# Routing in five groups behind the next row maxima, and the upper half of the down additions on VectorE

## The diff under test

The eight groups of the routing become five, of 5, 4, 3, 2 and 2 tiles. In each iteration VectorE runs `masked_scores` of the next tile ahead of the routing steps. The table writes of the tiles of a group up to its fourth come in one iteration. VectorE adds the down product to X from the ninth tile on. Three more filler products stand ahead of the expert stage.

```diff
+    POOL_ADDS = 2 * GT
-    KEEP_X, KEEP_H, KEEP_E = (7, 8), (12, 20), 29
+    KEEP_X, KEEP_H, KEEP_E = (7, 8), (12, 20), 32
-    GROUPS = ((0, 3), (3, 6), (6, 9), (9, 11), (11, 12), (12, 13), (13, 15), (15, 16))
+    GROUPS = ((0, 5), (5, 9), (9, 12), (12, 14), (14, 16))
-    SUM_AT = [t1 + 4 if t1 < 9 else t1 + 3 for _, t1 in GROUPS]
+    SUM_AT = [t1 + 4 if t1 < 12 else t1 + 3 for _, t1 in GROUPS]
     RANK_AT = [a + 1 for a in SUM_AT]
...
 # GpSimd
-            for t in range(NT):
+            for t in range(POOL_ADDS):
                 pool.wait_ge(down_scaled, t + 1)
                 nc.gpsimd.tensor_tensor(X[:, t], tmp[:, t % 2], X[:, t], ALU.add).then_inc(x2_added, 1)
...
-            rstd(3, NT - GT, NT, 1e-5, rs2_ready)
+            for t in range(POOL_ADDS - GT, NT, GT):
+                rstd(3, t, t + GT, 1e-5, rs2_ready)
...
-                    if it == RANK_AT[GROUP_OF[t]] + (t - t0) // 3 and t > t0:
+                    if it == RANK_AT[GROUP_OF[t]] + (t - t0) // 4 and t > t0:
                         put(t)
...
 # VectorE
-                    dve.wait_ge(x2_added, t - 1)
+                    dve.wait_ge(x2_added, min(t - 1, POOL_ADDS))
...
+            def add_down(t):
+                dve.wait_ge(down_scaled, t + 1)
+                at["added", t] = mark(V.tensor_tensor(X[:, t], tmp[:, t % 2], X[:, t], ALU.add))
+
             def x2_stats(t):
-                dve.wait_ge(x2_added, t + 1)
+                if t < POOL_ADDS:
+                    dve.wait_ge(x2_added, t + 1)
+                else:
+                    wait_step(at["added", t])
...
-                if 0 <= t - 2 < NT:
+                if 0 <= t - 2 < POOL_ADDS:
                     x2_stats(t - 2)
+                if POOL_ADDS <= t - 1 < NT:
+                    x2_stats(t - 1)
+                if POOL_ADDS <= t < NT:
+                    add_down(t)
...
+                if 0 < it + 1 < NT:
+                    masked_scores(it + 1)
                 for g, (t0, t1) in enumerate(GROUPS):
                     if it == RANK_AT[g]:
                         slots(g)
                         weights(g)
                     ...
-                if 0 < it + 1 < NT:
-                    masked_scores(it + 1)
```

## The program it belongs to

```python
x = x + tanh(g_xattn[0]) * L0_xattn(layernorm(x), ctx, ctx, fside)
x = x + tanh(g_ffn[0]) * L0_ffn(layernorm(x))          # ends in h @ w_down.T: the "down product"
x = x + tanh(g_xattn[1]) * L1_xattn(layernorm(x), ctx, ctx, mask)   # the "second attention"
x = x + tanh(g_ffn[1]) * L1_ffn(layernorm(x))

def L1_ffn(xt):
    scores = xt @ gate_w                       # 8 scores a row
    ew, ei = top_k(scores, 2); ew = softmax(ew)
    wE = sum(ew[None] * (ei[None] == arange(8)[:, None, None]), -1)
    h = gelu(einsum('td,edf->etf', xt, w1) + b1)
    o = einsum('etf,efd->etd', h, w2) + b2
    return einsum('et,etd->td', wE, layernorm(xt + o) * ln_g + ln_b)
```

## The kernel as it stood

| what | value |
|---|---|
| median of three runs | 567.67 us |
| the profiled execution, its own time | 568.97 us |
| its span in the profile | 566.9 us |
| busy: PE, DVE, ACT, POOL | 421.7, 434.9, 365.5, 331.9 us |
| chain that ended last, by engine | DVE 51%, PE 16%, POOL 9%, ACT 7%, issue 10% |
| `DVE L1892 RECIPROCAL`, division of one tile | x16, mean 1755 ns |
| `POOL L665 DMA_INDIRECT`, the table writes | x32, mean 1002 ns |

### Profiler output for the unedited kernel

How to read it: one execution, slowest core, us unless ns; L and a number is a source line. 1 busy time by engine, 2 the same in 40 slices (tenths; PEclk the granted TensorE clock), 3 DMA queues, 4 the chain that set the end, 5 groups by cost and what they waited for, 6 DMA issues and landing times.

```text
span 566.9 us, 11608 instructions
## 1 busy us (share of the span) xinstructions
PE 421.7 (74%) x2952; PEld 331.1 (58%) x2952; DVE 434.9 (77%) x2033; ACT 365.5 (64%) x1056; POOL 331.9 (59%) x571
## 2 busy tenths in 40 slices
PE   3576575576852898678998888628999999999900
PEld 2354354454541333357887777415999999999800
DVE  6899999999987389866889998880556665566626
ACT  3675688676762698726998775323777777777600
POOL 7377767777764153554323665563477777777530
PEclk9996587767665899978999998758999999999965
DMA  9950110100000000019920000001132222222139
GB/s 244 238 144 19 44 37 20 38 20 20 1 1 1 1 0 2 0 37 369 384 76 21 21 21 21 20 12 39 40 77 76 67 76 66 77 75 72 51 127 345
DMA packets 49807, 42.50 MB, mean 75 GB/s; under 512 B 29288, under 2 KB 43280, under 8 KB 49360
## 3 DMA queue, kind: packets, MB, share of 16 engines
q1 hardware_dynamic: 44256, 29.40, 17.7%
q0 software_dynamic: 4768, 10.28, 5.8%
q10 hardware_dynamic: 720, 2.10, 0.9%
HBM read 32.07 MB, written 9.70 MB: 74 GB/s over the span
## 4 chain that ended last, share of the span: by engine, by line
DVE 51%; PE 16%; issue 10%; POOL 9%; ACT 7%; DVEq 3%; DMA 3%; SPq 0%; POOLq 0%; ACTq 0%
PE bank L721 13%; DVE R L1469 7%; DVE EPB L1475 6%; POOL rsx L706 4%; DVE wT L1964 3%; DVE oT L1892 3%; DVE o_t L1953 3%; DVE st L1977 2%; DVEq L1951 2%; ACT R L1306 2%; DMA WR<-result 2%; POOL rsx L705 2%; DVE tmp L1972 2%; PE bank L1019 2%; DVE EPB L1507 2%
## 5 line engine op out<-in xcount | busy, mean ns | idle before, releaser
L721 PEld LDWEIGHTS bank<-xT,EPB 128*128 128x128 f32 x624 | 75.6, 192 | 3.5 <-issue 1.5
L721 PE MATMUL bank<-xT,EPB 128*128 128x128 f32 x624 | 76.1, 275 | 1.1 <-ACT xT L1403 1.1
L721 PE MATMUL bank<-R,K 128*128 x312 | 73.6, 379 | 0.0
L721 PEld LDWEIGHTS bank<-R,K 128*128 128x128 f32 x312 | 56.3, 190 | 6.1
L1964 DVE SCALAR_TENSOR_TENSOR wT<-tmp,mvx,R 128x256 f32<-128x256 f32 x39 | 19.7, 506 | 43.9 <-POOL rsx L706 43.9
L1469 DVE MAX8 R<-EPB 128x8 f32<-128x32 f32 x512 | 51.9, 176 | 1.5 <-ACT EPB L1146 1.4
L714 POOL DMA_INDIRECT wT<-tokens,tab x39 | 41.5, 1064 | 15.7 <-DMA tab<-slot_table 8.3
L486 POOL TENSOR_SCALAR rs<-mv 128x1 f32<-128x1 f32 (+1 forms) x68 | 16.3, 240 | 54.8 <-DVE mv L1430 29.2
L699 POOL DMA_INDIRECT result<-wT,tab x39 | 40.2, 1030 | 12.2 <-issue 10.6
L1400 ACT ACTIVATE EPB<-WR 128x1024 f32 x39 | 42.0, 1078 | 6.5 <-DVE tile_r L1941 6.2
L487 POOL TENSOR_TENSOR rs<-rs,minus_half 128x1 f32<-128x1 f32 (+1 forms) x68 | 41.7, 613 | 5.7
(11 more groups left out here) (273 smaller groups left out, 1264.5 us busy)
## 6 DMA issues: line engine op xcount, KB each, us to landing
WR<-in_fside_Bx8xSxS_dram SPq DMA_DIRECT2D x16, 256.0 KB, 2.9
WR<-in_L_ffn_w_dram SPq DMA_DIRECT2D x2, 2048.0 KB, 12.3
R<-in_L_ffn_w_dram SPq DMA_DIRECT2D x2, 2048.0 KB, 21.8
X<-in_x_dram SPq DMA_DIRECT2D x4, 512.0 KB, 5.6
tokens<-XN SPq DMA_DIRECT2D x16, 128.0 KB
WR<-result SPq DMA_DIRECT2D x3, 512.0 KB, 7.2
WR<-result ACTq DMA_DIRECT2D x3, 512.0 KB, 7.6
out_dram<-X SPq DMA_DIRECT2D x3, 512.0 KB, 6.3
```

The source lines that it names most:

```text
L721: return nc.tensor.matmul(out, lhsT, rhs, start=start, stop=stop)
```

## Timing with the edit

Slower: a run takes 1.2% more time than it did.

The changed kernel takes 575.17 us (median of 4 runs, 573.09 to 575.96), beside 567.7 us before. The ratio is 1.0123, with a 95% interval of 1.0097 to 1.015. It is slower by about 7 us.

The account below looks back on a forecast made before the run. VectorE was taken to bound the second attention once routing starts. The terms, -3 + 1.5 + 4 + 0.5 = +3 us at most, were taken as +2 us for overlap: 569.7 us, range 563.5 to 574.

Parts of the forecast that it names:

- within 0.5%: Outcome for the whole kernel: time within 0.5% of the old one, chance 0.40, beside 0.24 for faster and 0.36 for slower.
- VectorE saves 3 us before the fourteenth tile is divided: Second attention's routing: fewer groups take some 4 us off VectorE, less where TensorE then bounds the iteration, so 3 us saved.
- Late deviations cost 1.5 us: After the first group: reciprocal deviations queue behind eight GpSimd writes, ScalarE waits ahead of its copies for TensorE, 1.5 us lost.
- The last write comes 38 us after the fourteenth division instead of 34, so 4 us are lost: Second group, end of loop: GpSimd's write burst ends later, and all writes must land before the gather, 4 us lost.
- The additions on VectorE cost 0.5 us: Down product: VectorE's eight additions fall mostly into its waits; two stand ahead of the first maxima, perhaps 0.5 us lost.
- The fillers cost nothing: Ahead of the expert stage: the extra filler products run while the gather is awaited and cost nothing.
- +3 us at most, cut to +2 because the terms overlap: Whole kernel: the terms sum to +3 us, taken as +2 since late deviations and writes partly overlap VectorE's own work.

## Afterwards

### Why the prediction was wrong on the size, and where

The prediction said 569.7 us, in a range of 563.5 to 574, and thought "within 0.5%" likeliest. Measured were 575.17 us, 1.2% slower and outside the range. The forecast time lay on the right side of the old one, and GpSimd was rightly named, but the sum missed by 5.5 us.

The main cause: each group's places in the table are now worked out behind the maxima of the next tile, some 2 us later in the iteration, and the groups are so coarse that GpSimd writes eight times in one iteration. Deviations and writes queue one behind the other on GpSimd, ScalarE and TensorE wait, and the second group's places come 95.1 us after the first division. Behind them GpSimd has 31.6 us of work without a pause, which ends 6.3 us later than its last write did before. With only the placing moved back ahead of the maxima the places came at 89.0 us and the first gather 5.3 us sooner, both counted from the first division, and the kernel took 571.3 us, 3.9 less than with the change. With the same five groups and 44 fillers in both, the order and additions of before gave 568.0 us and those of the change 573.3. From VectorE's timeline, the division of the fourteenth tile, the maxima and the second group's places, first of the kernel after and then with the placing put back:

```profile
352.25 1.76 DVE L1905 RECIPROCAL oT<-bank 128x256 f32<-128x256 f32 x1
354.38 0.68 DVE L1783 TENSOR_REDUCE nmax<-bank 128x8 f32<-128x512 f32 x1
357.38 0.17 DVE L1890 TENSOR_TENSOR pair<-pair,rt 128x4 f32<-128x4 f32 x1
```

```profile
346.77 1.76 DVE L1905 RECIPROCAL oT<-bank 128x256 f32<-128x256 f32 x1
349.99 0.17 DVE L1890 TENSOR_TENSOR pair<-pair,rt 128x4 f32<-128x4 f32 x1
350.07 0.69 DVE L1783 TENSOR_REDUCE nmax<-bank 128x8 f32<-128x512 f32 x1
```

The places stand 5.1 us behind the division in the first and 3.2 in the second. In all kernels with five groups and bursts of eight writes the last write starts 31 to 32 us behind them, so that whatever holds them up arrives at the gather.

Point by point, all in us of the profiled pair:

- *VectorE saves 3 us before the fourteenth tile is divided.* By the division of the eleventh tile 1.2 us were gained (63.5 after the first division, before 64.7), since iterations without routing are bounded by TensorE at 6.0 us. Even with five groups in the old order the gain at the fourteenth tile was 1.3. The term was more than twice too large.
- *Late deviations cost 1.5 us.* This is the step that failed most. From the eleventh to the fourteenth division the kernel after takes 26.5 us, before 22.4: 4.2 lost. The deviations were late as forecast, but ScalarE waited twice in a row, 3.6 and 4.3 us, and TensorE's clock fell behind the waits, which the prediction did not have at all. Of the 4.2 us, 2.4 are lost up to the products in which the clock is low, 1.2 in them, and 0.5 behind them.
- *The last write comes 38 us after the fourteenth division instead of 34, so 4 us are lost.* Measured 37.2 (352.25 to 389.44) and 34.3. The mechanism was right and the size nearly, 2.9.
- *The additions on VectorE cost 0.5 us.* From the first scaling of the down product to the first division it was 0.3 (35.63 us against 35.36).
- *The fillers cost nothing.* In the profiled pair that held. But they now start 3.6 us before the last write ends (385.88 and 389.44), where before both stood at 383.1 us, and run out 2.06 us before the rows land; with the groups alone the clock fell in that gap and the first products took 3.04 instead of 2.02 us.
- *+3 us at most, cut to +2 because the terms overlap.* The measured terms are -1.2, +4.2, +2.9, +0.3 and some 0.2 ahead of the down product: +6.4 us, where the last write is 6.3 later. They are measured as stretches that follow each other, and so add up; the cut for an overlap had no row behind it. On the sum as it stood, +3 us, it made the miss larger.

The fallen clock shows in TensorE's timeline. First the kernel after, then the changed kernel with the maxima back behind the routing, where ScalarE's first wait is 1.4 us, and then the kernel before, the same products of the same tile:

```profile
343.12 0.61 PE L723 MATMUL bank<-ctx_d,mask_i 64*128 64x512 bf16 x2 [1.18 <-issue]
343.50 1.94 PE L723 MATMUL bank<-K,qT 64*128 64x256 f32 x8
345.37 1.97 PE L1021 MATMUL bank<-ident,EPB 128*128 128x128 f32 x8
347.13 1.91 PE L723 MATMUL bank<-xT,wT 128*128 128x128 f32 x8
```

```profile
342.99 0.39 PE L723 MATMUL bank<-ctx_d,mask_i 64*128 64x512 bf16 x2 [1.19 <-issue]
343.21 1.04 PE L723 MATMUL bank<-K,qT 64*128 64x256 f32 x8
344.18 1.09 PE L1021 MATMUL bank<-ident,EPB 128*128 128x128 f32 x8
345.11 1.06 PE L723 MATMUL bank<-xT,wT 128*128 128x128 f32 x8
```

```profile
341.41 0.39 PE L721 MATMUL bank<-ctx_d,mask_i 64*128 64x512 bf16 x2
341.64 1.53 PE L721 MATMUL bank<-K,qT 64*128 64x256 f32 x8
343.10 1.97 PE L1019 MATMUL bank<-ident,EPB 128*128 128x128 f32 x8
344.86 1.33 PE L721 MATMUL bank<-xT,wT 128*128 128x128 f32 x8
```

Beside the second kernel, which runs them at full clock, each group takes nearly twice as long, and from the first of these lines to the next transposes (350.29 against 347.31) 2.85 us are lost. But the kernel before has a dip of the clock of its own here: from 341.41 to the same transposes at 347.34 it takes 5.9 us, the kernel after 7.2 and the second one 4.3. So of what the change lost against the kernel before, the clock has 1.2 us. With the placing put back, the wait of 4.3 us stayed, the one before it was 1.4 us, and the clock was full in the same products; that it fell because of the two long waits together is argued from these rows and not shown by a run of its own.

Why did the expected gain of fewer groups not show anywhere? With the five groups alone VectorE divides the last tile 2.9 us sooner (99.0 us after the first instead of 101.9), but the last write starts where it did (120.6 against 120.4). The gain went into GpSimd's queue: the same 32 writes, more of them left for the end. With 44 fillers on top that kernel took 568.0 us, the same as before.

On why a write holds GpSimd for so long: the Trainium skill, page "DMA: Bandwidth & Descriptors", section "SWDGE vs HWDGE vs iDMA", says that for DMAs issued from GpSimd software on one of its cores computes the descriptors. The trace shows each write occupying GpSimd for 0.96 us, which fits this; it does not show what GpSimd does in that time. The Trainium skill's page "Perfetto Trace Analysis", section "DMA Instruction — SWDGE (GPSIMD)", says that the end of such a row is the end of the descriptor work and not the landing of the data; here the last write's row is 0.96 us long and its data landed 2.14 us after its start.

What stays open: the median of the changed kernel lies 7.5 us above that before, the profiled pair only 5.9. With 44 fillers the changed kernel took 573.3 us, which would fit a clock that falls ahead of the experts in some executions, but the intervals overlap. With the placing put back the kernel still took 3 us more than the one before in the same session (568.2); its profile has 0.3 us of this ahead of the gather and 1.2 behind, where its fillers end 2.96 us before the rows land and the first products take 3.06 instead of 2.02 us, and the rest is not explained. Five groups with the new order but without the eight additions on VectorE were not run.

### What to carry to other kernels

Batching small steps on the engine that looks full also batches the work that they release on the next engine: follow that engine's queue in order, item by item, and see what stands behind the burst and who waits for it. Where terms follow each other on one chain, do not cut their sum for overlap unless a row shows the slack. Where filler work bridges a wait, both its start and the end of the wait have to be checked again after a change, since here the fillers moved by 2.7 us and the gather by 6.1.

### What the runs showed of the hardware

An indirect DMA of one table column holds GpSimd for 0.96 us, with 0.30 us to the next, so some 1.27 us each, and the last twelve in a row (374.41 to 388.48 us in the kernel after) run at that rate without getting faster.

TensorE's granted clock fell to half, its level of 1.2 GHz, in the loop where its work thinned out. In the kernel after, by windows of the same columns as above:

```profile
332.00:338.00 6.00, 4.82 (x64) 4.16 (x54) 4.86 (x7) 2.93 (x13) 4.68 (x7) 1.00 0.05 4
338.00:342.00 4.00, 2.19 (x39) 1.35 (x37) 2.79 (x26) 2.76 (x10) 3.28 (x6) 1.00 0.11 33
342.00:348.00 6.00, 4.88 (x23) 4.07 (x24) 4.60 (x9) 3.29 (x13) 0.86 (x3) 0.52 0.08 23
```

It had been busy 4.8 of 6 us and then 2.2 of 4 before the clock fell, and it came back at about 349 us, having been busy without a gap from 343.1 us on. It fell there in the three profiles in which slots were late and writes came in bursts (the kernel after, and those with the deviation first and with 44 fillers added to the change), and at that place in none of the others with five groups, where it fell later. The kernel before and the changed kernel with the eight old groups have a dip of their own at 342 to 348 us, at 0.72.
